# Weight maxima by transfer, x hat in halves, x's rounding between the weights': the opening of an eight-core transformer block

**Profiler page.** One profiled execution on the slowest core, in us unless ns is written; L12 is line 12 of the kernel. 1 busy time (PEld: TensorE's weight loads), 2 busy tenths in 40 slices (PEclk: granted clock), 3 DMA queues, 4 the chain that ended last, 5 costly groups with the idle time before them and its releaser, 6 DMA issues.

```text
span 121.2 us, 2289 instructions; the slowest of 8 cores (119.1 to 121.2 us)
## 1 busy us (share of the span) xinstructions
PE 96.2 (79%) x597; PEld 51.3 (42%) x597; DVE 89.8 (74%) x249; ACT 61.3 (51%) x129; POOL 13.4 (11%) x27
## 2 busy tenths in 40 slices
PE   0394497879896699969889989797898896897692
PEld 0131254544744566645444537341335223653441
DVE  4058998789986548895785967787876887686960
ACT  3102624523462694881696634657787765514230
POOL 6507920000020020000000000010100020100000
PEclk9999769999999999995999999999999999999999
DMA  1899100000000000000000000000000000010001
GB/s 31 206 216 169 34 3 0 0 0 0 0 3 5 0 3 0 5 0 3 2 1 0 5 1 1 0 5 0 8 0 0 0 5 0 0 43 3 0 0 43
DMA packets 3739, 2.41 MB, mean 20 GB/s; under 512 B 656, under 2 KB 3728, under 8 KB 3728
## 3 DMA queue, kind: packets, MB, share of 16 engines
q1 hardware_dynamic: 3200, 2.02, 7.9%
q10 hardware_dynamic: 528, 0.26, 1.0%
HBM read 0.94 MB, written 0.26 MB: 10 GB/s over the span
## 4 chain that ended last, share of the span: by engine, by line
PE 49%; DVE 20%; issue 14%; ACT 8%; DMA 5%; DVEq 1%; POOL 1%; POOLq 1%; SPq 0%; ACTq 0%
PE PS L1062 7%; PE PS L916 5%; DMA w_raw<-w_gate_up 5%; DVE nmax L699 4%; PE PS L939 4%; PE PS L1050 3%; PE PS L1026 3%; PE PS L1046 3%; PE PS L940 3%; PE PS L987 3%; PE PS L1024 2%; PE PS L1020 2%; PE PS L1022 2%; ACT PR L421 2%; PE PS L1075 2%
## 5 line engine op out<-in xcount | busy, mean ns | idle before, releaser
L699 DVE TENSOR_REDUCE nmax<-PS 128x2 f32<-128x1024 f32 (+3 forms) x22 | 24.6, 1125 | 7.9 <-PE PS L1026 4.5
L916 PE MATMUL PS<-ident_bf 128*128 128x512 bf16 x85 | 23.9, 426 | 5.6 <-POOL ident_bf L321 4.9
L421 ACT ACTIVATE PR<-PS 128x512 f32<-128x512 f32 x40 | 21.8, 596 | 9.4 <-PE PS L1046 7.2
L916 PEld LDWEIGHTS PS<-ident_bf 128*128 128x128 bf16 x85 | 8.6, 106 | 15.9 <-issue 9.8
L308 POOL TENSOR_TENSOR rstd<-var,minus_half 128x1 f32<-128x1 f32 (+2 forms) x7 | 5.0, 710 | 90.7 <-DVE var L555 90.7
L1062 PE MATMUL PS<-PR,V 128*32 128x512 f32 x80 | 10.5, 604 | 0.0
L405 ACT CAST Q<-PS 48x512 bf16<-48x512 f32 x16 | 8.9, 582 | 2.2 <-PE PS L987 2.0
L1026 PE MATMUL PS<-K,Q 112*128 112x384 bf16 (+1 forms) x32 | 9.2, 309 | 0.0
L939 PE MATMUL PS<-wT,xqT 128*128 128x352 f32 x16 | 6.4, 483 | 1.8 <-ACT xqT L373 1.8
L1046 PE MATMUL PS<-Q,K 114*128 114x512 bf16 x24 | 7.5, 390 | 0.3 <-DVE X L719 0.3
L1024 PE MATMUL PS<-later_keys,ident_bf 128*128 128x128 bf16 x32 | 7.2, 225 | 0.5 <-DVE nmax L699 0.3
(11 more groups left out here) (134 smaller groups left out, 170.2 us busy)
## 6 DMA issues: line engine op xcount, KB each, us to landing
Q<-mask_row SPq DMA_DIRECT2D x1, 1024.0 KB, 8.4
w_raw<-w_gate_up SPq DMA_DIRECT2D x1, 320.0 KB, 4.9
X<-x ACTq DMA_DIRECT2D x1, 256.0 KB, 5.9
out<-X SPq DMA_DIRECT2D x4, 64.0 KB, 1.5
w_raw<-w_down SPq DMA_DIRECT2D x1, 176.0 KB, 5.6
Q<-n_part SPq DMA_DIRECT2D x8, 4.0 KB, 1.7
wproj<-wc_proj SPq DMA_DIRECT2D x1, 64.0 KB, 4.3
w_raw<-w_gate_up SPq DMA_DIRECT2D x1, 32.0 KB, 5.6
```

Of the source, the lines that this page charges most:

```text
L421: nc.scalar.activation(PR[:, u % PR_SLOTS, hg, :], PS[:, st_bank(at), :], ACT.Exp, scale=SCALE).then_inc(s_exp, 1)
L699: nc.vector.tensor_reduce(to, scores, AX.X, ALU.max, negate=True).then_inc(s_smr, 1)
L916: nc.tensor.matmul(PS[:, bank, :].rearrange("p (n c) -> p n c", c=P), ident_bf[:, :], ident_bf[:, :].unsqueeze(1).to_broadcast([P, 4, P]), ...
```

**Timings so far.**

| | before |
|---|---|
| time, median of 3 runs | 122.88 us (122.22 to 124.2) |
| the profiled execution: its time | 122.74 us |
| the profiled execution: span of the slowest core | 121.2 us (cores: 119.1 to 121.2) |
| TensorE matmul busy | 96.2 us, 79% of the span |
| VectorE busy | 89.8 us, 74% |
| ScalarE busy | 61.3 us, 51% |
| GpSimd busy | 13.4 us, 11% |
| chain that ended last, by engine | PE 49%, DVE 20%, issue 14%, ACT 8%, DMA 5% |
| transfer of w_gate_up's 640 rows, issue to landing | 4.9 us |
| transfer of w_gate_up's 64 rows | 5.6 us |
| transfer of x | 5.9 us |
| transfer of the mask rows | 8.4 us |

**Task.**

```python
def fp4_quant_dequant(x):                    # over the last dimension, blocks of 16
    scale = maximum(max(abs(xb)) / 6.0, 1e-12)
    xn = xb / scale
    return _GRID[searchsorted(_MID, abs(xn))] * sign(xn) * scale

def fp4_linear(x, w):
    return einsum('bsk,nk->bsn', fp4_quant_dequant(x), fp4_quant_dequant(w))

def ffn(x):                                  # H = 128, I = 352
    h = silu(fp4_linear(x, w_gate)) * fp4_linear(x, w_up)
    return fp4_linear(h, w_down)

x = x + 0.5 * ffn(layernorm(x))              # x is (8, 512, 128)
x = x + attention(layernorm(x))              # causal, 16 heads of 8, one key and value head,
x = x + 0.5 * ffn(layernorm(x))              # q = (x @ Wc_down) @ Wq_up, kv = (x @ Wc_down) @ Wkv_up
```

**Modification.** SyncE issues the mask rows' transfer only when the attention weights and x have landed. VectorE takes the maxima of w_gate_up in two instructions, one for each transfer, the second transfer with a semaphore of its own. ScalarE makes x hat of the first two tiles ahead of the magnitudes of the gate and up weights and that of the other two behind them. In VectorE's list the maxima of w_down and the shifts go ahead of w's normalization, the steps of x's first chain go between those of w, and its rounding ends before the second chain is normalized. TensorE multiplies the identity eight times between the two products of the fold and five times instead of four behind it, and twice instead of six times ahead of the first tile's transpose.

```diff
...
 
-WARM_X = [6, 0, 0, 0, 0, 0, 3, 10]
+WARM_X = [2, 0, 0, 0, 0, 0, 3, 10]
 WARM_H = [16, 0, 0, 0, 0, 0, 4, 8]
 
...
 
         s_x, s_wgu, s_wdn, s_wa, s_out = sem("x_loaded"), sem("w_gate_up_loaded"), sem("w_down_loaded"), sem("attn_weights_loaded"), sem("stored")
+        s_wgr = sem("w_gate_up_rest_loaded")
         s_zero, s_ident, s_const, s_pads = sem("consts_zeroed"), sem("identity_ready"), sem("consts_ready"), sem("w_pads_zeroed")
         s_mrow, s_qmask = sem("mask_row_ready"), sem("q_mask_loaded")
         QSTEPS = ("amax", "scale", "rec", "norm", "abs", "add", "take")
...
         def _(sp):
             whole = GU_TILES * P
             sp.dma_start(W[:, 0:whole].rearrange("p (t k) -> p t k", k=C), w_gate_up[0:whole, :].rearrange("(t p) k -> p t k", p=P)).then_inc(s_wgu, 16)
-            sp.dma_start(W[0:2 * I - whole, whole:whole + C], w_gate_up[whole:2 * I, :]).then_inc(s_wgu, 16)
+            sp.dma_start(W[0:2 * I - whole, whole:whole + C], w_gate_up[whole:2 * I, :]).then_inc(s_wgr, 16)
             sp.dma_start(W[:, 2 * IPAD:2 * IPAD + I], w_down).then_inc(s_wdn, 16)
             for to, of in ((wcd[:, :], wc_down), (wqkv[:, 0:HEADS * HD], wq_up), (wqkv[:, HEADS * HD:], wkv_up), (wproj[:, :], wc_proj)):
                 sp.dma_start(to, of).then_inc(s_wa, 16)
             sp.wait_ge(s_mrow, 1)
+            sp.wait_ge(s_wa, 16 * 4)
+            sp.wait_ge(s_x, 16)
             sp.dma_start(Q[0:MASKROWS, :, :], mask_row[:, :].unsqueeze(1).to_broadcast([MASKROWS, HEADS, T])).then_inc(s_qmask, 16)
             def load_maxima(i, qt):
...
         def _(act):
             act.dma_start(X[:, :, :], x.rearrange("(t p) c -> p t c", p=P)).then_inc(s_x, 16)
-            def normalize(g, to):
-                sub, tiles = LN_GROUPS[g]
-                act.wait_ge(s_shift, g + 1)
-                for t in tiles:
-                    last = nc.scalar.activation(to(t), X[:, t, :], ACT.Identity, bias=shift[:, sub, t:t + 1], scale=rstd[:, sub, t:t + 1])
-                return last
+            def first_hats(p):
+                for t in range(p * UNIT, (p + 1) * UNIT):
+                    last = nc.scalar.activation(xn[:, t, :], X[:, t, :], ACT.Identity, bias=shift[:, 0, t:t + 1], scale=rstd[:, 0, t:t + 1])
+                last.then_inc(s_xn, 1)
             def magnitudes_w(part, cols):
                 act.wait_ge(s_ws["norm"], part + 1)
...
             act.wait_ge(s_ident, 1)
             nc.scalar.activation(spare[:, :], half[:, 0:1], ACT.Silu)
+            act.wait_ge(s_shift, 1)
+            first_hats(0)
             magnitudes_w(0, slice(0, 2 * IPAD))
-            normalize(0, lambda t: xn[:, t, :]).then_inc(s_xn, UNITS)
+            first_hats(1)
             fold()
             magnitudes_x(0)
             magnitudes_x(1)
...
                     quantize_h(step, n)
             dve.wait_ge(s_pads, 1)
-            dve.wait_ge(s_wgu, 32)
-            quantize_w("amax", 0)
+            whole = GU_TILES * P
+            dve.wait_ge(s_wgu, 16)
+            nc.vector.tensor_reduce(w_amax[:, 0:whole // BLK], blk(W[:, 0:whole]), AX.X, ALU.max, apply_absolute_value=True)
+            dve.wait_ge(s_wgr, 16)
+            nc.vector.tensor_reduce(w_amax[:, whole // BLK:2 * IPAD // BLK], blk(W[:, whole:2 * IPAD]), AX.X, ALU.max,
+                                    apply_absolute_value=True).then_inc(s_ws["amax"], 1)
             dve.wait_ge(s_x, 16)
             statistics(0)
             moments(0)
             quantize_w("scale", 0)
             variance(0)
             quantize_w("rec", 0)
-            quantize_w("norm", 0)
-            shifts(0)
             dve.wait_ge(s_wdn, 16)
             quantize_w("amax", 1)
+            shifts(0)
+            quantize_w("norm", 0)
+            quantize_w("scale", 1)
+            quantize_x("amax", 0)
             quantize_w("add", 0)
-            quantize_w("scale", 1)
+            quantize_x("scale", 0)
             quantize_w("take", 0)
+            quantize_x("rec", 0)
+            quantize_w("back", 0)
+            quantize_x("norm", 0)
+            quantize_x("amax", 1)
+            quantize_x("add", 0)
+            quantize_x("scale", 1)
+            quantize_x("take", 0)
+            quantize_x("rec", 1)
+            quantize_x("back", 0)
+            quantize_x("norm", 1)
             quantize_w("rec", 1)
-            quantize_x("amax", 0)
-            quantize_w("back", 0)
-            quantize_x("scale", 0)
-            quantize_x("amax", 1)
-            quantize_x("rec", 0)
-            quantize_x("scale", 1)
-            quantize_x("norm", 0)
-            quantize_x("rec", 1)
-            quantize_x("norm", 1)
-            for step in ("add", "take", "back"):
-                quantize_x(step, 0)
             for step in ("add", "take", "back"):
                 quantize_x(step, 1)
             quantize_w("norm", 1)
...
             def fold():
                 pe.wait_ge(s_wa, 16 * 4)
                 nc.tensor.transpose(PS[0:LAT, 4, 0:C], wcd[:, :], ident[:, :]).then_inc(s_fold, 1)
+                keep_warm(0, 8)
                 pe.wait_ge(s_folded, 1)
                 nc.tensor.matmul(PS[:, 5, 0:NAT], wcdT[:, :], wqkv[:, :], start=True, stop=True).then_inc(s_fold, 1)
...
             pe.wait_ge(s_ident, 2)
             keep_warm(0, 12)
             fold()
-            keep_warm(0, 4)
+            keep_warm(0, 5)
             gate_up_weights()
             x_transposed(0)
             x_transposed(1)
```

**Predicted.** It took one chain to bound the first 20 us: w_gate_up's second transfer, then VectorE's rounding of w and x up to the gates. Gates 0.2 us earlier, w_down's rounding gaining 0.4, gave 122.5 us, range 121.6 to 123.6.

**After the run.** Slower: a run takes 1.5% more time than it did.

| | before | after |
|---|---|---|
| time, median (lowest to highest) | 123.09 us (122.22 to 124.2) | 125.06 us (124.53 to 125.28) |
| ratio to before | | 1.0153, 95% interval 1.0119 to 1.0187 |
| the profiled execution: time, span of the slowest core | 122.74, 121.2 us | 124.53, 123.0 us |
| TensorE matmul busy, slowest core | 96.2 us | 97.4 us |
| VectorE busy, slowest core | 89.8 us | 90.0 us |

The change made the kernel slower by 1.5%. The slowest core is core 4 in the profile before and core 2 in the profile after. The timeline of the kernel after has these rows of the four engines where the earlier trace rows lie: start, duration (us), instruction.

A forecast was written before the change was run, and what follows sets the result against it.

The forecast's parts named there:

- the fillers lift the half clock between 14 and 17.6 us: TensorE ahead of the gates: fillers were to lift the half clock (0.56) of 14 to 17.6 us, off the chain.
- The prediction's case for slower: First FFN: clock falls anyway, thirteen fillers take about 0.85 us each, gates start 1.1 us later, 124.0 us; no separate chance.
- The statistics were to start at 7.4 us: VectorE's token statistics, behind w's maxima: start at about 7.4 us instead of 8.08.
- the 0.7 us that the earlier maxima were to win: VectorE's maxima of w_gate_up, split by transfer: most of 0.95 us removed, token statistics 0.7 us earlier.
- w's normalization was to start at 10.4: VectorE, behind the shifts that wait for GpSimd's root: start at 10.4 us against 10.20 before, spending the 0.7.
- the 18.35 of the sum: ScalarE's copies of gate and up weights, behind the second half's magnitudes: about 18.35 us, against 17.86 before.
- the forecast 0.2 us at the gates: Start of TensorE's gates in the first FFN: 19.9 us, 0.2 earlier than before.
- The 0.4 us forecast for w_down's rounding: Rounding of w_down in the first FFN: was to gain 0.4 us.

**Why the prediction was wrong.**

The prediction was 122.5 us in a range of 121.6 to 123.6. Measured was 125.06, a ratio of 1.0153 (1.0119 to 1.0187). Faster by a little was forecast, and the kernel became slower by 1.5%.

The main cause is TensorE's clock at the gates of the first two tiles. Fillers are the multiplications of the identity that TensorE does where it would stand idle. With the change's counts of them (eight more in the fold, one more behind it, four fewer ahead of the first tile's transpose), the gates' products run at half clock, 1.2 instead of 2.4 GHz: on the slowest core the granted clock from 20 to 26 us is 0.58 and was 1.00, and the first eight products take 4.89 us instead of 2.60. From the first gate to the copy of w_down's transposes it is 8.28 us on the mean of the cores and was 6.37. The old order of VectorE and ScalarE with only these counts took 124.74 us, 1.0158 of before; the new order with the old counts took 122.96, 1.0008. So the fillers carry the whole loss.

The step that failed is the prediction's sentence that the fillers lift the half clock between 14 and 17.6 us, "where the chain does not run through TensorE". The fillers did not lift it: behind the eight in the fold TensorE still waited 2.55 us on the slowest core, and the granted clock from 14 to 17.6 us was 0.61, where it had been 0.56. Nor did it stay there. On four cores it lasted from the fold into the gates, and on the other four the clock held through the fold and fell between 18 and 22 us, on the gates or just ahead of them. And that the chain does not run through TensorE there held on the core that was read, but on four of the eight cores of the kernel before it did: the fillers at half clock put the gates 12.79 to 12.94 us behind the statistics, against 12.04 or 12.05 on the others.

The counts, tried one by one, show the same. The cut from six fillers to two alone, under the new order, took 124.22 us (1.0100, 1.0056 to 1.0144): the clock fell in the fold as before and was low at the gates on six of eight cores. With six back and the fold's eight kept it was 124.34 (1.0128, 1.0061 to 1.0195): ahead of the gates the clock stayed full on five cores and fell late on three, where fillers at half clock then delayed the gates (by 0.75 us on the slowest core, which lost some 0.8 more in a second stretch of half clock from 55 to 61 us). With six ahead and eighteen in the fold it was 122.91 (0.9987, 0.9958 to 1.0017), with the full clock at the gates of every core. The Trainium skill, "TensorE: Matmul & The Clock Gate", section "Part 1: The HAM clock gate", says that "the default state is throttled, and activity releases the throttle". The traces agree: the clock was 0.50 behind a wait of 2.83 us in the fold (slowest core, six ahead and eight in the fold), and 1.00 all through the first FFN with a wait of 0.57 (slowest core, eighteen in the fold). The same page's section "HAM oscillation — how this bites in real kernels" tells of work that starts cold behind a wait, as the gates do here.

The prediction's case for slower had the clock fall all the same, and named 124.0 us. That it points the right way is in part luck: it priced thirteen fillers at 0.85 us each, where four of them at half clock took 1.89 us before, 0.47 each, and it put the loss in a later start of the gates by 1.1 us. The gates started at 19.73 us on the mean of the cores and at 19.70 before; the products themselves were slow, which no term of the sum had.

The steps ahead of the gates came in the forecast order, but some of their sizes were off. The statistics were to start at 7.4 us and started at 7.57. But the 0.7 us that the earlier maxima were to win came from one core's loads, which landed some 1.2 us apart (5.95 and 7.14, from issue and time to landing). On the slowest core after the change they landed 0.4 apart (6.56 and 6.96), and the statistics start 0.61 behind the second instead of 0.94: about 0.3 us won, an estimate. w's normalization was to start at 10.4, behind GpSimd's root, and did at 10.59: the time that the earlier maxima won went into that wait. The magnitudes of x's second half hold up the copies of the weights on ScalarE, as forecast, at 18.98 instead of the 18.35 of the sum. Of these 0.63 us, 0.17 are the later statistics, and 0.37 are w's "add" on VectorE, which took 1.33 us instead of 0.96. From the statistics to the gates the forecast has 12.5 us, and it took 12.83, on all eight cores. So of the forecast 0.2 us at the gates nothing came, and the order alone left the time where it was. The 0.4 us forecast for w_down's rounding did not come either: its normalization started at 20.90, and at 20.48 before.

**What to carry to other kernels.**

A filler on TensorE is part of a schedule of its clock. When fillers or waits move, read the granted clock over the products that the chain runs through, on every core: a stretch of half clock that was over ahead of them cost nothing on the slowest core here, one that reached the fillers just ahead put the gates some 0.8 us later, and on the gates it cost about 2 us. Cutting fillers because TensorE looks filled elsewhere is a change to the critical chain, and so is adding them.

**What the runs showed of the hardware.**

The cores of one execution lose the clock at different times: with the old order and the change's fillers the granted clock from 20 to 22 us was 1.00 on cores 0 and 3 and 0.50 on cores 1 and 2. The length of a wait did not settle it: in the kernel after, TensorE waited 1.19 us in the fold on core 0 and 1.22 on core 5, and from 16 to 18 us the granted clock was 0.50 on the first and 1.00 on the second. The time follows the slowest of eight, so a kernel whose median core is no slower can still lose, as the new order with six fillers ahead and eight in the fold shows: its median core took 120.7 us (120.8 before), its slowest 123.6 (121.2 before).

The granted clock in the rows reads 1.00 from 3 to 10 us in the kernel before, but the twelve fillers there took 5.28 us, 0.44 each, and sixteen later ones 3.61, 0.23 each. So ahead of the first fall that a trace shows, the length of a filler tells the clock better than that reading.

VectorE's "add" over w took 1.33 us on all eight cores with the new order and 0.96 with the old. GpSimd's selects of the mask ran beside it in both orders. In the old one they took longer themselves (two in 2.64 us, 1.22 in the new), and the small scale of w_down beside them took 0.61 us instead of 0.26. What holds VectorE there wasn't tried.
